# Leaving GpSimd's drain out of the exit of a two-layer attention and expert kernel

## The chip, the cores and the metric

The kernel runs on one core of one Trainium2 chip. The metric is the device time of one execution in microseconds (us), as a median of several runs. Before the change it is 470.54 us, the median of three runs of 469.69, 470.54 and 471.28 us.

## The reference

The input `x` is 16 sequences of 64 tokens of 256 numbers, 1024 tokens in all. Four steps are added to it one after the other, each of the layer norm of what is there by then:

```
x = x + L0_xattn(layernorm(x), ctx, ctx)     # 32 query heads of 8, 8 key/value heads
x = x + L0_ffn(layernorm(x), ...)            # 8 experts, 2 per token, ternary weights, 8-bit activations
x = x + L1_xattn(layernorm(x), ctx, ...)     # 16 heads, latent keys and queries, rotary positions
x = x + L1_ffn(layernorm(x), ...)            # 32 masked experts of one weight, the best one per token
return x
```

For the change only the last step matters: for every token the expert with the largest router logit is chosen, the token is multiplied by that expert's masked ternary weight, scaled and added to the token itself.

## The kernel before

In the stages the engines share the work so. Layer 0's attention runs first, tile by tile, with the expert weights of layer 0 quantized beside it. Then the tokens are sorted by expert into 23 blocks of 128 rows; GpSimd gathers each block's rows from device memory (line 582) and scatters each block's result back (line 589), 46 indirect transfers in all. Layer 1's attention follows, TensorE's longest stretch. Then the tokens are sorted by their one expert: GpSimd gathers 8 blocks (line 611, from `x_tok` into `dg`), TensorE multiplies, VectorE adds each product into `dg` or `acc` (line 1862).

GpSimd ends the kernel alone. For each of the 8 blocks it waits until VectorE has added the last product, adds the two sums, and scatters the block's 128 rows to the output with an indirect transfer. At the end it waits until all 8 of these have landed. Its program ends with these lines:

```
for b in range(NT):
    ...
    link(pool.tensor_tensor(dg[:, b, H:2 * H], dg[:, b, H:2 * H], acc[:, b, :], ALU.add))      # line 620
    pool.indirect_dma_start(out=out, ..., in_=dg[:, b, H:2 * H], ...).then_inc(out_stored, 16)  # line 621
pool.wait_ge(out_stored, 16 * NT)                                                               # line 623
```

In all GpSimd issues 62 indirect transfers: 23 and 23 in layer 0's experts, 8 and 8 in layer 1's.

Of the kernel before, what the change touches and what calls it, by code (L numbers as in the profile page):

```python
# [98 lines left out]
def build(nc, x, ctx_in, cst_in, sel_in, kv_in, router_w, ffn_w, fold_in,  # L99
          weight_t, scale, masks_t, router_dt, out):  # L100
    with ExitStack() as ctx:
# [268 lines left out]
        acc_cleared = sem("acc_cleared")  # L370
        dg_turned, dgT_ready, pT_ready, z_ready, z_added = (sem(n) for n in ("dg_turned", "dgT_ready", "pT_ready", "z_ready", "z_added"))

        block = ctx.enter_context(nc.Block())

        def rows_back(b):
# [1601 lines left out]
```

## Time and profile before

| what | value |
|---|---|
| median of three runs | 470.54 us (469.69 to 471.28) |
| the profiled execution, first to last instruction | 469.0 us |
| TensorE busy | 376.7 us, 80% |
| VectorE busy | 346.5 us, 74% |
| ScalarE busy | 211.4 us, 45% |
| GpSimd busy | 142.1 us, 30% |
| indirect transfers that GpSimd issues | 62 |

The profile gives the profiled execution's own time as its span, from the start of the first instruction to the end of the last one; no other time of that execution is recorded. It is 1.54 us below the median of the runs, which are timed without a profile; what lies around the first and the last instruction is in those 1.54 us.

Drains, branches and semaphore instructions are in the trace, but they are not counted as busy, and the table of the costliest groups and the chain of waits leave them out. The view of one source line shows them, with the letter q behind the engine's name (POOLq is GpSimd's sequencer).

### The profile page before, as it was taken

What the parts mean: (1) busy time and instruction counts of PE and PEld (TensorE: products, weight loads), DVE (VectorE), ACT (ScalarE), POOL (GpSimd) and SP (SyncE); (2) the same over time, 40 slices, a digit from 0 to 9 for tenths busy, and PEclk for the clock granted to TensorE, in tenths of its full rate; (3) what the DMA queues carried; (4) which work ended last, traced back from release to release, by engine and by line L of the source; (5) the groups of instructions that cost most, each with busy time, mean ns of one, the idle gap of its engine ahead of it and who ended that gap; (6) DMA issues with size and microseconds to landing.
All of it is one profiled execution on the core that took longest, in us unless ns stands there. A gap on an engine that the chain in (4) does not pass through costs nothing.

```text
span 469.0 us, 10587 instructions
## 1 busy us (share of the span) xinstructions
PE 376.7 (80%) x3670; PEld 258.2 (55%) x3677; DVE 346.5 (74%) x872; ACT 211.4 (45%) x466; POOL 142.1 (30%) x149
## 2 busy tenths in 40 slices
PE   2565787881487777898999999999999989548991
PEld 1344565671244444676655665665664778436881
DVE  4999998988788999679677787787776544753551
ACT  1578886726168778776112132232232221235440
POOL 1065000020557776402012421421421410061432
PEclk9989977965579999999999999999999999959997
DMA  8984553051125463162021121121120102241010
GB/s 300 420 325 163 225 206 123 2 180 47 31 62 216 157 178 125 58 211 107 1 92 42 49 92 42 51 91 34 59 91 31 61 1 92 90 143 49 25 36 22
DMA packets 16895, 50.77 MB, mean 108 GB/s; under 512 B 2072, under 2 KB 6304, under 8 KB 14800
## 3 DMA queue, kind: packets, MB, share of 16 engines
q1 hardware_dynamic: 13984, 42.46, 25.1%
q0 software_dynamic: 2864, 7.68, 5.4%
q8 instruction: 30, 0.49, 0.4%
q14 instruction: 17, 0.14, 0.1%
HBM read 43.44 MB, written 6.69 MB: 107 GB/s over the span
## 4 chain that ended last, share of the span: by engine, by line
PE 56%; DVE 19%; issue 8%; ACT 7%; POOL 5%; DMA 3%; SPq 0%; DVEq 0%; ACTq 0%; POOLq 0%
PE bank L948 16%; PE bank L1160 8%; PE bank L964 6%; PE bank L1034 5%; PE bank L975 3%; DVE mx L1443 3%; PE bank L989 2%; PE bank L654 2%; POOL y_rows L589 2%; PE bank L807 2%; PE bank L1013 2%; PE bank L999 2%; POOL xg L582 2%; ACT W L1193 1%; PE bank L725 1%
## 5 line engine op out<-in xcount | busy, mean ns | idle before, releaser
L1654 DVE TENSOR_TENSOR roped<-bank,cst 128x512 f32<-128x512 f32 x96 | 61.1, 685 | 29.2 <-PE bank L948 28.2
L601 POOL TENSOR_TENSOR WE<-WE,wT 128x512 f32<-128x512 f32 x32 | 41.7, 1331 | 109.3 <-DMA WE<-_L_ffn_expert_masks_dram 109.3
L948 PE MATMUL bank<-XNT_hi,AW_hi 128*128 128x512 f32 x96 | 42.1, 438 | 0.0
L948 PE MATMUL bank<-XNT_lo,AW_hi 128*128 128x512 f32 x96 | 38.0, 396 | 0.0
L948 PE MATMUL bank<-XNT_hi,AW_lo 128*128 128x512 f32 x96 | 37.6, 392 | 0.0
L1323 ACT ACTIVATE qrT<-bank 128x512 f32<-128x512 f32 x16 | 8.7, 595 | 62.1 <-PE bank L975 62.1
L964 PE MATMUL bank<-roped,MW 128*64 128x512 f32 x128 | 31.0, 605 | 0.0
L1034 PE MATMUL bank<-VW,ctxT 128*128 128x256 f32 x128 | 30.7, 385 | 0.0
L582 POOL DMA_INDIRECT xg<-x_rows,owner_b x23 | 22.9, 996 | 23.8 <-DVE owner_b L420 14.9
L1317 ACT ACTIVATE prob<-prob 128x512 f32<-128x512 f32 x16 | 10.1, 632 | 44.3 <-DVE prob L1664 44.3
L948 PEld LDWEIGHTS bank<-XNT_hi,AW_hi 128*128 128x128 f32 x96 | 18.2, 189 | 19.4 <-issue 11.4
L589 POOL DMA_INDIRECT y_rows<-y,slot x23 | 22.7, 988 | 17.4 <-ACT y L1274 14.0
L807 PE MATMUL bank<-W,xgT 128*128 x86 | 25.6, 423 | 2.9 <-ACT xgT L1256 2.6
L1185 ACT ACTIVATE pT<-bank 128x512 f32<-128x512 f32 x32 | 19.3, 604 | 16.0 <-PE bank L687 16.0
L1193 ACT ACTIVATE W<-raw 128x1024 bf16<-128x1024 f32 x24 | 25.4, 1060 | 0.0
L818 PE MATMUL bank<-identf,hid 128*128 128x128 f32 x92 | 15.4, 291 | 11.6 <-ACT hid L1278 6.9
L1034 PEld LDWEIGHTS bank<-VW,ctxT 128*128 128x128 f32 x128 | 23.2, 190 | 2.6
L1443 DVE TENSOR_REDUCE mx<-bank 128x8 f32<-128x512 f32 x32 | 19.8, 681 | 5.2 <-PE bank L654 5.2
L1160 PE MATMUL bank<-WE,pT_d 128*128 x80 | 21.4, 408 | 1.3 <-issue 0.6
L1268 ACT ACTIVATE hidT<-bank,less_magic 128x512 bf16<-128x512 f32 x23 | 15.8, 687 | 11.7 <-PE bank L818 11.2
L687 PE MATMUL bank<-identf,pnat 128*128 128x128 f32 x128 | 20.9, 298 | 0.0
L948 PEld LDWEIGHTS bank<-XNT_hi,AW_lo 128*128 128x128 f32 x96 | 18.2, 189 | 4.4
(298 smaller groups left out, 895.0 us busy)
## 6 DMA issues: line engine op xcount, KB each, us to landing
raw<-in_L_ffn_w_dram SPq DMA_DIRECT2D x8, 1536.0 KB, 6.6
fold<-in_L_xattn_fold_dram SPq DMA_DIRECT2D x8, 1024.0 KB, 5.5
WE<-_L_ffn_expert_masks_dram SPq DMA_DIRECT2D x8, 1024.0 KB, 5.4
kv<-in_keys_values_dram SPq DMA_DIRECT2D x8, 656.0 KB, 7.5
yg<-y_rows SPq DMA_DIRECT2D x8, 256.0 KB, 4.9
x_tok<-pay SPq DMA_DIRECT2D x8, 256.0 KB, 2.2
X<-in_x_dram SPq DMA_DIRECT2D x4, 256.0 KB, 9.5
ctx_sb<-in_ctx_dram SPq DMA_DIRECT2D x1, 768.0 KB, 18.0
```

Of the source, the lines that this page charges most:

```text
L582: pool.indirect_dma_start(out=xg[j % 4][:].bitcast(U32), out_offset=None, in_=x_rows, in_offset=bass.IndirectOffsetOnAxis(ap=RB.owner[:, j ...
L589: pool.indirect_dma_start(out=y_rows, out_offset=bass.IndirectOffsetOnAxis(ap=slot[:, b:b + 1], axis=0), in_=y[b % 4][:], in_offset=None). ...
L601: pool.tensor_tensor(WE[:, e], WE[:, e], wT[:], ALU.mult).then_inc(WE_ready, 1)
L687: mm = pe.transpose(bank[4 + kvl % 2][:, c * P:(c + 1) * P], pnat[kvl][:, c * P:(c + 1) * P], identf[:])
L807: mm = pe.matmul(bank[2 + 2 * m - par][:], xgT[par][:, k * P:(k + 1) * P], W[:, bass.ds(e, 1), m, k * FF:(k + 1) * FF].rearrange("p a i -> ...
L948: mm = pe.matmul(bank[g][:], a[:, k, c * P:(c + 1) * P], b[:, k, g * 512:(g + 1) * 512], start=k == 0 and i == 0, stop=k == 1 and i == 2)
L964: pe.matmul(bank[2 + g][half(h, g) * S:(half(h, g) + 1) * S, :], MW[u][:, r, at:at + S], roped[n][:, r, :], start=r == 0, stop=False, skip ...
L1034: mm = pe.matmul(bank[t % 4][:, 0:H], ctxT[:, u, t * P:(t + 1) * P], VW[:, u, :], start=u == 0, stop=u == NU - 1)
L1160: mm = pe.matmul(bank[4 + r % 4][:, 0:H], pT_d[r % 4][:, k * P:(k + 1) * P], WE_k[:, bass.ds(e, 1), k, :].rearrange("p a o -> p (a o)"), s ...
L1193: ins = act.activation(W[:, e, m, :], raw[e % 3][:, m, :], ACT.Abs, accum_out=w_sum[e % 2][:, m:m + 1])
L1443: dve.tensor_reduce(mx[:, kvl, :], bank[kvl][:].rearrange("p (h s) -> p h s", s=S), AX.X, ALU.max).then_inc(nat_read, 1)
L1654: ins = dve.tensor_tensor(roped[n][:, r, :].rearrange("p (b s) -> p b s", s=S), src, cst[:, None, at:at + S].to_broadcast([P, 8, S]), ALU. ...
```

## The change

One argument is given to the `Block`:

```
-        block = ctx.enter_context(nc.Block())
+        block = ctx.enter_context(nc.Block(no_gpsimd_drain=True))
```

## Rows read from the trace of the kernel before

**Rows 1.** The page: span; busy us, share of the span and instructions by engine.
```profile
span 469.0 us, 10587 instructions
PE 376.7 (80%) x3670; PEld 258.2 (55%) x3677; DVE 346.5 (74%) x872; ACT 211.4 (45%) x466; POOL 142.1 (30%) x149
```

**Rows 2.** Chain of waits, its last 10 us: start us, us, what.
```profile
459.44 0.49 DVE dg L1862
...
460.01 0.72 POOL dg L620
460.74 0.27 issue
461.00 0.99 POOL out_dram L621
```

**Rows 3.** Stretches: length, busy us by engine (instructions), TensorE clock, DMA share, GB/s.
```profile
460.00:463.50 3.50, 0.00 (x0) 0.00 (x0) 0.00 (x0) 0.00 (x0) 1.71 (x2) 0.95 0.11 37
463.50:469.00 5.50, 0.00 (x0) 0.00 (x0) 0.00 (x0) 0.00 (x0) 0.00 (x0) 0.50 0.00 0
```

**Rows 4.** Source line 101, the exit: duration ns min/median/max, first and last start us.
```profile
L101 POOLq EVENT_SEMAPHORE  x2: 17/17/17, 468.8 to 468.9; - x2
L101 SPq DRAIN  x1: 123/123/123, 405.4 to 405.4; - x1
L101 ACTq DRAIN  x1: 429/429/429, 455.8 to 455.8; - x1
L101 PEldq DRAIN  x1: 1188/1188/1188, 457.9 to 457.9; - x1
L101 DVEq DRAIN  x1: 497/497/497, 459.5 to 459.5; - x1
L101 POOLq COMPARE_BRANCH  x1: 38/38/38, 463.5 to 463.5; - x1
L101 POOLq DRAIN  x1: 5141/5141/5141, 463.6 to 463.6; - x1
L101 SPq EVENT_SEMAPHORE  x1: 17/17/17, 468.9 to 468.9; - x1
...
L101 PEldq EVENT_SEMAPHORE  x1: 51/51/51, 469.0 to 469.0; - x1
```

**Rows 5.** DMA issues of the program: median us from issue to landing, last column.
```profile
xg<-x_rows,owner_b POOLq DMA_INDIRECT x23, 2.7
y_rows<-y,slot POOLq DMA_INDIRECT x23, 2.7
dg<-x_tok,owner_d POOLq DMA_INDIRECT x8, 3.7
out_dram<-dg,owner_d POOLq DMA_INDIRECT x8, 2.4
```

**Rows 6.** Source line 1968, what stands ahead of the Block: columns as in rows 4.
```profile
L1968 POOLq EVENT_SEMAPHORE  x2: 17/17/17, 0.5 to 0.6; - x2
L1968 SPq DRAIN  x1: 7/7/7, 0.0 to 0.0; - x1
L1968 DVEq DRAIN  x1: 10/10/10, 0.1 to 0.1; - x1
L1968 ACTq DRAIN  x1: 8/8/8, 0.1 to 0.1; - x1
...
L1968 POOLq DRAIN  x1: 171/171/171, 0.3 to 0.3; - x1
...
L1968 PEldq EVENT_SEMAPHORE  x1: 51/51/51, 0.7 to 0.7; - x1
```

**Rows 7.** Source lines 582 and 589, GpSimd's issues in layer 0's experts: columns as in rows 4.
```profile
L582 POOL DMA_INDIRECT xg<-x_rows,owner_b x23: 949/979/1211, 119.8 to 177.4; - x23
L589 POOL DMA_INDIRECT y_rows<-y,slot x23: 972/988/1009, 137.1 to 199.7; - x23
```

## The prediction

> **What bounds the kernel now.** I read the page first: TensorE is busy 80% of the span and VectorE 74% [rows 1]. That is an average over 469.0 us and says nothing of a change that touches the exit alone. So the second view is the end of the chain of waits [rows 2]. The reader is to see two things there. The last steps are VectorE's last addition, GpSimd's addition and GpSimd's last scatter, one behind the other. And the chain stops at 461.00 + 0.99 = 461.99 us, while the span ends at 469.0: 7.0 us are left that no row of the chain names.
>
> The third view cuts that end into stretches [rows 3]. From 460.0 to 463.5 us GpSimd alone works, two instructions, and the output's last bytes move. From 463.5 to 469.0 us no engine is busy at all and no byte moves. A stretch of 5.5 us with nothing in it is not idle time that other work could fill; it is on the path, because the program doesn't end before it is over.
>
> The fourth view is the source line of the exit, which lists what the busy columns leave out [rows 4]. SP, ACT, PE and DVE have ended their drains early: the latest is DVE's, begun at 459.5 and 0.50 us long, so over at 460.0. (PE's, 1.19 us from 457.9, is over at 459.1.) GpSimd comes out of its wait for the stores with the branch at 463.5 us. Its own drain begins at 463.6 and takes 5141 ns, to 468.8. Two semaphore instructions of GpSimd and one on each of the others follow, and at 469.0 us all is over.
>
> **The change part by part.** Removed: one GpSimd drain, 1 x 5.141 us [rows 4]. What lies beside it? Nothing, by the stretch [rows 3]. Who waits for it? All four other engines, at their last semaphore instruction, and through them the end. So all of it is on the path, 5.14 us. What is late next, once it is gone? The wait for the stores at line 623, which is over at 463.5 us; it stands ahead of the drain in GpSimd's program and stays. The last scatter begins at 461.0 and lands 2.4 us later [rows 2, 5], at 463.4, so this wait is real and sets the new end.
>
> Does the drain wait for something that is then waited for elsewhere? The landing of every transfer has already been waited for: the 8 stores by line 623, the 54 others by the engines that read what they brought or by the sync engine ahead of its reload. And no byte moves in the stretch [rows 3]. So the 5.14 us are GpSimd's own work, not a transfer's.
>
> What that work is the trace doesn't say. One other GpSimd drain is in the trace, ahead of the program, and takes 0.171 us [rows 6]. Between the two lie 62 indirect transfers (23 + 23 + 8 + 8, rows 5). If the surplus were bookkeeping for them it would be (5.141 - 0.171) / 62 = 0.080 us each. That is an estimate from these rows, not a reading, but it matters for the rivals.
>
> Added: by what the argument does, nothing but semaphore instructions. The trace shows no such barrier by itself, so I bound it. From below: the handshake after the drain lasts from 468.8 to 469.0 us, 0.2 us [rows 4], and the new one could at best save that, -0.2 us. From above: a whole barrier with its drains, the one ahead of the program, takes 0.7 us from the first drain to the last semaphore instruction [rows 6], so at most 0.7 - 0.2 = 0.5 us more than the handshake now, and 0.17 us more if GpSimd kept a short drain like the one there, 0.7 us together. I take 0: the row nearest to it is the handshake that stands there now, with the same five engines and the same last arrival, GpSimd. The drains of the four other engines stay; GpSimd's last 3.5 us cover them (460.0 against 463.5), and without that cover they would cost up to 0.5 us, DVE's.
>
> [...]
>
> **The sum.** Span: 469.0 - 5.14 + 0 = 463.86 us. The runs' median is 470.54 - 469.0 = 1.54 us over the span of the profiled execution, and I keep that as it is, since the change has no part in what lies ahead of the first instruction: 463.86 + 1.54 = 465.40 us, 1.1% less.
>
> **The rivals.**
>
> *The drain's work is only put off.* If the drain clears away what 62 issues left behind, somebody may have to clear it after all: the 0.171 us drain ahead of the program in the next execution, which stands on the path of every engine [rows 6], or whatever runs behind the last instruction. Then the time stays 465.4 + 5.14 = 470.5 us. For it: the drain works 5 us with nothing in flight. Against it: only 1.54 us of the measured time lies outside the span, so little of what happens there is measured; and the drain ahead of the program has found nothing of 5 us to clear [rows 6]. I give it 0.10. [...]
>
> *The change doesn't take the drain out.* If GpSimd's exit still held one that waits as long, the time would be 470.5 us. Against it speaks the argument's description. 0.03.
>
> *A part of it stays.* If the new barrier waited for something of a transfer's length, such as the 2.4 us of a store's landing [rows 5], the time would be 465.4 + 2.4 = 467.8 us. Nothing is in flight by then, so 0.03.
>
> *Slower: the issues pay for it.* Uncleared leftovers could make GpSimd's 62 indirect issues of the next execution longer, each having to clear a place before it writes. The place is the stretch from 119.8 to 199.7 us and the 16 issues of layer 1. An issue takes 0.98 us, the longest, the very first, 1.21 us [rows 7], so a surplus of 0.23 us has been seen. With it on all 62 and none of it hidden, the time would be 465.4 + 62 x 0.23 = 479.7 us. It decides from (5.14 + 1.41) / 62 = 0.11 us for each issue on, where the loss is over the gain and 0.3% more. Against it: the 46 issues of layer 0 already run one after the other with no drain between them, and they don't grow: the medians are 0.98 and 0.99 us, and no scatter is over 1.01 [rows 7]. 0.03.
>
> **How the numbers follow.** My forecast has 0.81, deferral 0.10, no effect 0.03, a part 0.03, slower 0.03. The predicted time is the likeliest case's, 465.4 us. Its own range takes the barrier's bounds, -0.2 and +0.7, and the runs' scatter, -0.85 and +0.74 about the median: 465.4 - 1.05 = 464.3 and 465.4 + 1.44 = 466.8 us. To hold 8 in 10 with a little of the forecast beyond these ends, it reaches up to the case in which a part stays: 464.3 to 467.8 us. A measurement of this kernel can tell about 0.3%, 1.41 us, from no change. Faster by more than that: forecast and part, 0.84. Within it: deferral and no effect, 0.13. Slower: 0.03.
>
> **What would show it.** Right: in the view of the exit's source line no GpSimd drain, the four other drains with about the durations they have now, GpSimd's branch still near 463.5 us, its semaphore instructions right behind it, and a span near 463.9 us. The drain ahead of the program stays near 0.17 us, the issues near 0.98 us. Wrong by deferral: a head drain of some 5 us with the span at 469, or a span of 463.9 with runs still at 470.5. Wrong on the other side: issues longer than 1.1 us throughout.

## The result and the profile after

| | before | after |
|---|---|---|
| median | 470.38 us (8 runs, 467.61 to 475.18) | 465.14 us (8 runs, 462.09 to 468.54) |
| ratio to before | | 0.9891, 95% interval 0.9857 to 0.9926 |
| profiled execution, its own time | not recorded | 465.40 us |
| profiled execution, span | 469.0 us | 463.6 us |

The change makes the kernel 1.1% faster, 5.1 us of 470.4 by the ratio (3.5 to 6.7 by its interval). The ratio, here and below, is taken over the runs that are at most 1.5% above the fastest of their kernel, so it is not the quotient of the two medians. The page's first lines of the changed kernel (span; busy us, share and instructions by engine) answer to [rows 1]:

```profile
span 463.6 us, 10596 instructions
PE 377.5 (81%) x3676; PEld 258.5 (56%) x3677; DVE 346.0 (75%) x872; ACT 211.5 (46%) x466; POOL 142.0 (31%) x149
```

No engine's busy time differs from before by more than 0.8 us (PE 0.8 us more, DVE 0.5 us less). The span is 5.4 us shorter. The view of the exit's source line (duration ns min/median/max, first and last start us) answers to [rows 4]:

```profile
L101 SPq EVENT_SEMAPHORE  x2: 17/17/17, 404.8 to 463.5; - x2
...
L101 PEldq EVENT_SEMAPHORE  x2: 51/51/51, 458.9 to 463.5; - x2
...
L101 POOLq EVENT_SEMAPHORE  x2: 17/17/17, 463.4 to 463.5; - x2
L101 SPq DRAIN  x1: 123/123/123, 404.6 to 404.6; - x1
L101 ACTq DRAIN  x1: 439/439/439, 455.6 to 455.6; - x1
L101 PEldq DRAIN  x1: 1188/1188/1188, 457.6 to 457.6; - x1
L101 DVEq DRAIN  x1: 514/514/514, 459.2 to 459.2; - x1
L101 POOLq COMPARE_BRANCH  x1: 38/38/38, 463.2 to 463.2; - x1
```

The row of GpSimd's drain, 5141 ns, is gone. The other four drains stand, and each of these engines now counts up the first semaphore with an instruction of its own (x2 instead of x1) instead of with its drain. GpSimd's two semaphore instructions follow its branch at once: 463.2, 463.4, 463.5. So these rows show what the section on the change says of the argument: four drains, of 123, 439, 1188 and 514 ns, none on GpSimd, and beside them and GpSimd's branch only semaphore instructions, two on each engine, of 17 to 51 ns.

The stretches of the end (columns as in [rows 3], the engines in the order PE, PEld, DVE, ACT, POOL) show that the empty one is 0.4 us long now, where it was 5.5:

```profile
460.00:463.20 3.20, 0.00 (x0) 0.00 (x0) 0.00 (x0) 0.00 (x0) 1.47 (x2) 1.00 0.12 41
463.20:463.60 0.40, 0.00 (x0) 0.00 (x0) 0.00 (x0) 0.00 (x0) 0.00 (x0) 1.00 0.00 0
```

The chain of waits (start us, us, what) ends as in [rows 2], 0.24 us earlier, and what GpSimd issues and drains elsewhere is as long as in [rows 6, 7]:

```profile
459.77 0.72 POOL dg L620
460.50 0.27 issue
460.76 0.99 POOL out_dram L621
```

```profile
L1968 POOLq DRAIN  x1: 169/169/169, 0.3 to 0.3; - x1
...
L582 POOL DMA_INDIRECT xg<-x_rows,owner_b x23: 950/978/1210, 120.2 to 176.8; - x23
L589 POOL DMA_INDIRECT y_rows<-y,slot x23: 969/985/1006, 136.6 to 199.2; - x23
L611 POOL DMA_INDIRECT dg<-x_tok,owner_d x8: 946/950/1067, 411.3 to 420.2; - x8
L621 POOL DMA_INDIRECT out_dram<-dg,owner_d x8: 988/988/1007, 428.8 to 460.8; - x8
```

So the 5.4 us between the spans of the two profiled executions (469.00 and 463.59) are 5.14 us of drain, 0.24 us by which the last scatter came earlier in this execution, and 0.03 us of the exit itself: from the branch's end to the span's end it was 5.50 us with the drain, 0.36 without it, and is 0.33 us now.

### The profile page after: what moved, and what is told of

Same layout as the page of the kernel before. It is cut to its first block, busy times and chain, and to the rows that moved or that the text cites. A ratio compares the mean times of both kernels' runs of the same rounds, so it can differ in the third digit from the quotient of the medians.

```text
span 463.6 us, 10596 instructions
## 1 busy us (share of the span) xinstructions
PE 377.5 (81%) x3676; PEld 258.5 (56%) x3677; DVE 346.0 (75%) x872; ACT 211.5 (46%) x466; POOL 142.0 (31%) x149
## 3 DMA queue, kind: packets, MB, share of 16 engines
q0 software_dynamic: 2864, 7.68, 5.5%
## 4 chain that ended last, share of the span: by engine, by line
PE 55%; DVE 20%; issue 8%; ACT 8%; POOL 5%; DMA 3%; SPq 0%; DVEq 0%; ACTq 0%; POOLq 0%
PE bank L948 16%; PE bank L1160 8%; PE bank L964 6%; PE bank L1034 5%; PE bank L975 3%; PE bank L654 2%; POOL y_rows L589 2%; DVE mx L1443 2%; ACT W L1193 2%; PE bank L989 2%; PE bank L1013 2%; PE bank L999 2%; PE bank L807 2%; POOL xg L582 2%; ACT pnat L1179 1%
## 5 line engine op out<-in xcount | busy, mean ns | idle before, releaser
L687 PE MATMUL bank<-identf,pnat 128*128 128x128 f32 x128 | 21.9, 310 | 0.0
```

Source lines behind the costliest of these rows:

```text
L687: mm = pe.transpose(bank[4 + kvl % 2][:, c * P:(c + 1) * P], pnat[kvl][:, c * P:(c + 1) * P], identf[:])
```

## The experiments

My theory was that a GpSimd drain clears what each software transfer (one that GpSimd itself issues) since the last drain has left, some 0.080 us each, and that at the exit nothing else runs beside it. Its rivals: a drain has a fixed price of 5 us; it waits for something at the end of the program; its work comes back somewhere else. Each kernel ran ten times, except where another number is given, with executions of the kernel before beside it on the same chip: 25 with a median of 469.45 us, for the two drains and the more transfers 19 with 470.80 us. In kernels with added lines the numbers behind them are shifted by one to five.

### The drain alone, put back by hand

```
             pool.wait_ge(out_stored, 16 * NT)
+            pool.drain()          # in the changed kernel
```

> The changed kernel with a drain written as the last instruction of GpSimd's own program, behind the wait for the stores. If the drain alone makes the difference: about 5.14 us for it and a time of 470.3, a span 5.2 us longer than that of the changed kernel. If the exit's barrier form or something else gave the gain: a time near 465.1 with a short drain, or something between.

Measured: 469.11 us against 469.45 before, ratio 0.9993 (0.9958 to 1.0028), span 469.5 us. The drain in the view of its source line:

```profile
L624 POOLq DRAIN  x1: 5138/5138/5138, 464.1 to 464.1; - x1
```

This is the kernel with the new barrier and with the drain, and it takes as long as the kernel before. So the drain is the difference, and the form of the barrier has no price that shows in the time (the interval is 1.6 us wide on either side; by the rows of the changed kernel the exit itself is 0.03 us shorter).

### Two drains, one behind the other

```
             pool.wait_ge(out_stored, 16 * NT)
+            pool.drain()          # in the kernel before, whose exit drains again
```

> The kernel before with a second drain right ahead of the one at its exit, at the end of GpSimd's own program. Backlog theory: the first takes 5.1 us, the second, with nothing left, about 0.1 to 0.2 us, the time is 470.6. Fixed theory: 5.1 us twice, 475.5.

Measured: 470.85 us in one run against 470.80, span 468.9 us. The two drains:

```profile
L624 POOLq DRAIN  x1: 5138/5138/5138, 463.5 to 463.5; - x1
...
L101 POOLq DRAIN  x1: 34/34/34, 468.7 to 468.7; - x1
```

The second takes 34 ns. A drain of GpSimd has no fixed price of 5 us, and it doesn't wait for anything at the program's end; what the first has done, the second doesn't do again.

### An early drain, with the one at the exit kept

```
+            pool.drain()          # behind layer 0's 46 transfers
             link(pool.memset(minus_half[:], -0.5))
```

> The kernel before with one more GpSimd drain, behind the 46 transfers of layer 0's experts, where GpSimd then has nothing to do for 16 us; the drain at the exit stays. Backlog theory (a drain clears what each transfer since the last drain left, 0.080 us each, plus 0.17): the early drain takes about 3.9 us, hidden, and the one at the exit 0.17 + 16 x 0.080 = 1.5 us, so the time falls by about 3.7 us to 466.8. Fixed theory (any drain behind transfers takes some 5 us): both take about 5.1 us and the time stays at 470.4. Theory of a settling time at the end (the drain waits for something that the last stores left): the exit's drain stays at 5.1, the early one may be short, the time stays at 470.4.

Measured: 466.48 us against 469.45, ratio 0.9930 (0.9903 to 0.9956), that is 3.3 us less (2.1 to 4.6). Its drains, by their source lines:

```profile
L592 POOLq DRAIN  x1: 5036/5036/5036, 200.6 to 200.6; - x1
...
L101 POOLq DRAIN  x1: 1377/1377/1377, 465.1 to 465.1; - x1
```

GpSimd's timeline around the early one, with the last scatter of layer 0 and the instruction behind the drain (start us, us):

```profile
200.85 0.97 POOL L589 DMA_INDIRECT y_rows<-y,slot  x1 [1.69 <-ACT y L1275]
205.73 0.10 POOL L593 MEMSET minus_half<- 128x8 f32 x1 [3.90 <-issue]
```

The drain at the exit has shrunk to 1377 ns for the 16 transfers that were left to it, which is 3.76 us less, near what the time shows. With the empty one's 34 ns that is 84 ns a transfer; the next 46 cost (5138 - 1377) / 46 = 82 ns each. The early drain has to be read with care: its row begins at 200.6, before the scatter ahead of it is issued, so 1.2 of its 5.04 us are that issue. From the scatter's end at 201.82 to its own end at 205.66 it works 3.83 us, as 46 x 82 ns + 34 ns = 3.81 would be. Here it costs nothing, because GpSimd has nothing else to do: behind the small fill that follows the drain it waits 8.12 us more, for VectorE.

### The early drain without the one at the exit

The same line in the changed kernel.

> The changed kernel with the same early drain. Backlog theory: 3.9 us of drain where GpSimd is idle, the time stays at 465.1. Fixed theory: 5.1 us there, just as hidden, 465.1. If work that is left uncleared slows the 16 later issues, they get shorter here than in the changed kernel; I expect them at 0.95 to 1.01 us in both.

Measured: 465.67 us in four runs against 469.45, ratio 0.9906 (0.9875 to 0.9937), span 463.7 us. The 16 later issues have medians of 949 ns (the gathers) and 988 ns (the stores), 950 and 988 without any drain (the rows of lines 611 and 621 above). What isn't cleared doesn't slow them, and a hidden drain and no drain give the same span, 463.7 and 463.6 us.

### The drain in place of the wait for the stores

```
-            pool.wait_ge(out_stored, 16 * NT)     # in the kernel before
```

> The kernel before without GpSimd's wait for the 8 stores ahead of the exit; the drain at the exit, which stays, begins behind the last issue and covers the landing. If the drain's 5.1 us are work that needs no landing: it begins 1.4 us earlier and ends 1.4 us earlier, 469.0 us. If it first waits for the last landing and then works 5.1 us: no change, 470.4, and a drain row of about 6.6 us. If part of the work runs while the store is in flight: between the two.

Measured: 466.81 us against 469.45, ratio 0.9959 (0.9928 to 0.9989), 1.9 us less (0.5 to 3.4), span 467.3 us. The drain and the semaphore instructions behind it in the exit's view, and then the last scatter in the timeline:

```profile
L101 POOLq EVENT_SEMAPHORE  x2: 17/17/17, 467.1 to 467.2; - x2
...
L101 POOLq DRAIN  x1: 6372/6372/6372, 460.7 to 460.7; - x1
```

```profile
460.89 0.99 POOL L621 DMA_INDIRECT out_dram<-dg,owner_d  x1 [0.28 <-POOL dg L620]
```

As in the early drain, the row begins ahead of the issue. From the issue's end at 461.88 to the drain's end at 467.03 are 5.15 us, the same work as behind the wait, and it began while the store was in flight (2.4 us from issue to landing). So the work needs no landing before it begins; the wait of line 623 and the drain simply stood one behind the other. That is the first of the three expectations: from the last scatter's start to the drain's end it is 6.14 us here and was 7.76 with the wait, 1.6 us less.

### More transfers, with and without the drain

```
             for u in range(NU):
                 pool.wait_ge(unit_loaded[u], 48)
+                for k in range(4):                  # 32 stores of 64 bytes in all
+                    pool.dma_start(tiny_rows[4 * u + k:4 * u + k + 1, :], ones[0:1, 0:16]).then_inc(tiny_stored, 16)
```

The 32 are waited for behind this loop. Without the drain, in the changed kernel:

> The changed kernel with 32 more software transfers from GpSimd, 64 bytes each into a scratch tensor, four ahead of each group of masks in layer 1's attention, where GpSimd waits for the masks anyway. A control for the next run: some 30 us more of issues on GpSimd, hidden under its wait, so 465.1 us by every theory; up to 1 us more if the masks get late for the last step.

With it, in the kernel before:

> The same 32 small transfers in the kernel before, with the drain at its exit. Backlog per transfer: the drain takes 0.17 + 94 x 0.080 = 7.7 us and the time is 472.9. Backlog per byte or per descriptor: the 32 add little to the 2864 packets of the 62, the drain stays near 5.2 us, the time at 470.4. Fixed: 5.14 us, 470.4.

Measured: 468.26 us without the drain, ratio 0.9929 (0.9892 to 0.9965), and 475.44 us with it, ratio 1.0092 (1.0053 to 1.0131), both against 470.80. The drain of the second, and the software queue (packets, MB, share of 16 engines) in the kernel before and in this one:

```profile
L101 POOLq DRAIN  x1: 7754/7754/7754, 465.1 to 465.1; - x1
```

```profile
q0 software_dynamic: 2864, 7.68, 5.4%
...
q0 software_dynamic: 3888, 7.69, 5.5%
```

7754 ns for 94 transfers are 2616 more than 5138 for 62, 82 ns for each of the 32. They move 64 bytes each, the others whole blocks of 128 rows: the price goes by the transfer, not by its bytes. It doesn't go by packets either. The expectation took the 32 to add little to the 2864 packets, but they add 1024. At the price of the 62 by packets, (5138 - 34) / 2864 = 1.78 ns, these would be 1.8 us instead of the measured 2.6; and the 16 transfers of layer 1, with 1024 packets too, cost 1.34 us in the early drain's run. By transfers all three groups come to 82 to 84 ns each. What the drain does for each, no run shows. Between the medians of the two kernels lie 7.2 us, near the drain's 7.75.

Both times missed their expectations. (So did the length of the 32 issues: at a median of 491 ns in the control they are 16 us, not 30.) The control's median is 2.5 us under that of the kernel before instead of 5.2, 3.3 us by the ratio (1.6 to 5.1), so in the time alone the miss is barely clear. With the drain the time rose by 4.3 us by the ratio (2.5 to 6.2), where the drain grew by 2.6. The place is in the timelines of VectorE and GpSimd (start us, us). The control's, with TensorE's next transposes:

```profile
367.12 1.98 POOL L603 DMA_DIRECT2D tiny_rows<-ones  x4 [10.43 <-DMA WE<-_L_ffn_expert_masks_dram]
369.11 4.95 POOL L605 TENSOR_TENSOR WE<-WE,wT 128x512 f32<-128x512 f32 x4
...
371.11 3.51 DVE L1675 TENSOR_TENSOR prob<-prob,s_stat 128x512 f32<-128x512 f32 x1
...
376.23 1.39 PE L1004 MATMUL bank<-identf,prob 128*128 128x128 f32 x8 [2.96 <-DVE prob L1675]
```

The same instruction with the transfers and the drain:

```profile
367.68 3.58 DVE L1675 TENSOR_TENSOR prob<-prob,s_stat 128x512 f32<-128x512 f32 x1
```

The changed kernel's:

```profile
365.57 4.97 POOL L601 TENSOR_TENSOR WE<-WE,wT 128x512 f32<-128x512 f32 x4 [12.91 <-DMA WE<-_L_ffn_expert_masks_dram]
...
369.77 1.31 DVE L1670 TENSOR_TENSOR prob<-prob,s_stat 128x512 f32<-128x512 f32 x1
...
371.95 0.69 DVE L1670 TENSOR_TENSOR prob<-prob,s_stat 128x512 f32<-128x512 f32 x1
...
372.70 1.09 PE L999 MATMUL bank<-identf,prob 128*128 128x128 f32 x8 [0.77 <-DVE prob L1670]
```

And the control's stretches beside that instruction and behind it (columns as in [rows 3]):

```profile
371.00:374.70 3.70, 2.27 (x11) 1.66 (x9) 3.67 (x3) 0.07 (x1) 3.07 (x3) 1.00 0.00 0
374.70:382.00 7.30, 5.77 (x50) 4.78 (x52) 1.55 (x4) 1.19 (x2) 0.00 (x0) 0.77 0.00 0
```

The small transfers push the last group of mask products back by 2 us, into VectorE's scaling of the probabilities. That instruction takes 0.69 us when alone; beside GpSimd's products it takes 1.31 us in the changed kernel and 3.51 us in the control, and in both it ends some 0.55 us after they do. In the seven traces without the small transfers it takes 1.24 to 1.39 us, in the two with them 3.51 and 3.58. The second scaling comes later by that, and TensorE's transposes wait for it, 2.96 us instead of 0.77. In the 7.3 us behind, TensorE's granted clock is 0.77 on the mean, where it was 1.00 just before and is 1.00 in the changed kernel's same stretch. From the start of that scaling to the start of the last scatter it is 94.8 us in both kernels with the small transfers and 90.5 to 91.0 us in the seven others: by the traces they cost about 4 us. So VectorE's instruction is held up beside GpSimd's products: by 2.82 us over its 0.69, longer than one of these products of 1.24 us. By what, no run shows.

## Why the prediction was right

- **What bounds the end.** Right. The exit's view, not the busy columns, had the row. With the drain put back by hand a row of 5138 ns and the time of the kernel before came back (ratio 0.9993).
- **The drain, 5.14 us on the path.** Right: 5.14 by the row, 5.1 by the ratio (3.5 to 6.7).
- **What is late next.** Right: the wait for the last store. The branch behind it is at 463.2 us and now sets the end.
- **The new barrier, 0 between -0.2 and +0.7.** Right: -0.03 us by the rows.
- **The estimate of 0.080 us a transfer.** Right in kind: 0.084, 0.082 and 0.082 behind 16, 62 and 94 transfers. Its constant, 0.171 us from the drain ahead of the program, was wrong: a drain behind a drain takes 34 ns.
- **The time around the span, 1.54 us.** Mis-sized. It was the difference between a median and the span of one execution, two different runs. In the eight runs of the changed kernel, each with its own span, it is 1.76 to 1.92 us. The 0.27 us by which it was too short in the profiled execution (465.40 - 463.59 = 1.81) met the 0.24 us by which the last scatter came earlier, so the forecast of 465.4 met that execution for a part by chance.
- **The scatter.** The range of 464.3 to 467.8 was worked out from three runs, -0.85 and +0.74 us. The eight runs after reach from 462.09 to 468.54. The median lies well inside; two single runs lie below the range and one above.
- **Deferral.** It didn't come. The drain ahead of the program takes 169 ns after the change as well, and the time around the span is no longer than in kernels that drain at the exit: 1.76 to 1.95 us in the profiled runs of those put back by hand, drained early, drained twice and drained with 94 transfers, and 1.76 to 1.96 us in the 44 runs of the kernel before beside the experiments, against 1.76 to 1.92 us here. What clears the leftovers between two executions, or whether anything has to, no run shows.
- **Slower issues.** They didn't come either: medians of 978 and 985 ns here, 979 and 988 before [rows 7].

How long a drain takes differs widely by its place: ahead of the program those of SP, ACT, PE and DVE take 7 to 10 ns and GpSimd's 171 ns before the change and 169 after; at the exit GpSimd's takes 5141 ns behind 62 transfers, and with nothing left 34 ns.

## What to carry to other kernels

Compare the end of the chain of waits with the end of the span; where they are microseconds apart, look at the source line of the exit for instructions that no busy column counts. In these runs a drain of GpSimd cost 82 to 84 ns for each software transfer since the last one, on the path when it stands at the end. Where every transfer's landing has been waited for by a semaphore, leaving it out saved its length and nothing measured here paid for it, though what becomes of its work between two executions is not shown. Where it has to stay, an earlier drain in a stretch in which GpSimd is idle takes most of it off the end, here 3.76 of 5.14 us. And take the time around the span from one and the same run, not from a median and another run's profile.

## What the runs showed of the hardware

A GpSimd drain's row can begin ahead of its work: in the run with the early drain kept and in the one without the wait it began 0.2 us ahead of the issue in front of it (200.6 against 200.85 us; 460.7 against 460.89) and so shows 1.2 us more than what lies behind that issue (5.04 and 3.83 us; 6.37 and 5.15 us). The work overlaps the landing of the last store: without the wait it is 5.15 us from the end of that store's issue to the drain's end, with the landing 2.4 us after the issue's start; behind the wait the drain takes 5.14. Its length goes by the number of transfers, 82 to 84 ns each behind 16, 62 and 94 of them, not by their bytes or packets. And VectorE's scaling of the probabilities (128x512) took 3.51 and 3.58 us beside GpSimd's products instead of 0.69, so small transfers that should have cost nothing cost about 4 us by the traces.
